# Two graph attention layers on one core: first layer masked on TensorE with GpSimd codes and per-tile projection; second layer with VectorE scores and an fp32 mixture

### What does this kernel compute?

```python
def L0(hidden, adj, W, b):          # W: 4 x 128, b: 4
    e = einsum('knd,md->knm', hidden[None] * W[:, None], hidden) + b[:, None, None]
    e = leaky_relu(e, 0.2)
    alpha = where(adj == 1, e[0], NEG)      # entries 2, 3, 4 would take e[1], e[2], e[3]
    return softmax(alpha, axis=-1) @ hidden
def L1(input, adj, W, a):           # W: 128 x 128, a: 256 x 1
    h = input @ W
    e = (h @ a[:128, 0])[:, None] + (h @ a[128:, 0])[None, :]
    e = where(adj > 0, leaky_relu(e, 0.2), NEG)
    return elu(softmax(e, axis=1) @ h)
h = maximum(layernorm(x), 0);  x = x + L0(h, adj, W0, b0)
h = maximum(layernorm(x), 0);  x = x + L1(h, adj, W1, a1)
```

### Which lines change?

In the first layer GpSimd makes all of a tile's codes in one instruction, and TensorE adds the mask in all four quarters; VectorE's `add_mask` and its share of the codes go (for tile 0 alone VectorE makes the codes). `columns` goes: VectorE now normalizes a finished tile inside `close`, and TensorE transposes it and projects it at once by the weight with two score columns beside it (`turn_u`, `project_u`); the products are kept in fp32 (`hf1`). Between the layers TensorE spreads the column scores over all partitions (`spread_t`), and two fp32 rows `t_b` and `t_b4` are kept. In the second layer there are no logit matmuls and no steep part: VectorE makes a quarter's leaky scores from those rows by one instruction (`leaky`) and adds the code with the row maximum by another (`logits`); a whole quarter of 1024 is transposed into one PSUM tile, ScalarE copies it to SBUF in fp32 (`keep_turned`), and the mixture is one fp32 matmul per 128 rows where there were two fp16 ones; nothing is projected afterwards. The diff is cut to its core.

```diff
+            def to_codes(i, h, pair):
+                pool.wait_ge(L[0].adj[h], (pair + 1) * 16)
                 wait(pool, L[0].z, (i - 1) * QUARTERS)
+                wait(pool, L[0].kept[h], pair * 16)
+                settle(pool, pool_settled)
+                nc.gpsimd.tensor_scalar(code[h][:, :], adj_in[h][:, :], 1, -1, ALU.subtract, ALU.max).then_inc(codes, QUARTERS)
+            pool.wait_ge(turned_low, 2 * GROUPS)
+            to_codes(1, 1, 0)
             with pool.Fori(1, T // 2) as k:
+                to_codes(k * 2, 0, k)
+                to_codes(k * 2 + 1, 1, k)
...
-                        else:
-                            nc.tensor.matmul(dst, t_pick[0:3, :], t_rows[0:3, cols], start=True, stop=False)
-                        if by_pe:
-                            mm = nc.tensor.matmul(dst, far[:, :], code[h][:, cols], start=False, stop=True)
+                        nc.tensor.matmul(dst, g_hi, hT_hi[:, cols], start=True, stop=False)
+                        nc.tensor.matmul(dst, g_hi, hT_lo[:, cols], start=False, stop=False)
+                        nc.tensor.matmul(dst, g_lo, hT_hi[:, cols], start=False, stop=False)
+                        mm = nc.tensor.matmul(dst, far[:, :], code[h][:, cols], start=False, stop=True)
                     mm.then_inc(S.z, 1)
...
+                        if there(i - 2) and q == 3:
+                            pe.wait_ge(u_ready, i - 1)
+                            turn_u(one_u[:, :], ov[h]).then_inc(u_turned, 1)
+                        if there(i - 3) and q == 0:
+                            pe.wait_ge(u_kept, i - 2)
+                            project_u(ov[1 - h]).then_inc(projected, 1)
...
+            def spread_t():
+                pe.wait_ge(t_ready, 1)
+                for g in range(GROUPS):
+                    for b in range(CB):
+                        t = g * CB + b
+                        mm = nc.tensor.transpose(t_bank(g)[:, b * P:(b + 1) * P], t_col[:, t:t + 1].to_broadcast([P, P]),
+                                                 ident[:, :])
+                    mm.then_inc(t_spread, 1)
...
+            def layer1():
+                S = L[1]
+                def turn(i, h, q):
+                    pe.wait_ge(S.probs, i * QUARTERS + q + 1)
+                    if is_stage(i, 0) and q < 2:
+                        pe.wait_ge(t_kept_a, GROUPS)
+                    wait(pe, S.block, i * QUARTERS + q - 1)
+                    for b in range(QB):
+                        at = q * QW + b * P
+                        mm = nc.tensor.transpose(zp[q % 2][:, b * P:(b + 1) * P], prob[h][:, at:at + P], ident[:, :])
+                    mm.then_inc(S.turned, 1)
+                def mix(i, h, q):
+                    pe.wait_ge(S.block, i * QUARTERS + q + 1)
+                    if is_stage(i, 0):
+                        pe.wait_ge(h1_scaled, q + 1)
+                    if q == 0:
+                        wait(pe, less_ready, i - 1)
+                    for b in range(QB):
+                        t = q * QB + b
+                        mm = nc.tensor.matmul(ov[h][:, 0:D + 1], pT[q][:, b * P:(b + 1) * P], hf1[:, t, 2:H1],
+                                              start=(t == 0), stop=(t == T - 1))
+                    mm.then_inc(S.mixed, 1)
...
+                def keep_turned(i, q):
+                    act.wait_ge(S.turned, i * QUARTERS + q + 1)
+                    wait(act, S.mixed, (i - 1) * QUARTERS + q + 1)
+                    nc.scalar.activation(pT[q], zp[q % 2][:, :], ACT.Copy).then_inc(S.block, 1)
...
-                    ins = nc.vector.tensor_scalar(one_u[:, :], xs[:, bass.ds(j * D, D)], one_col[:, 0:1], 0.0, ALU.subtract, ALU.max)
-                elif step in (3, 4):
-                    settle(dve, spare)
-                    ins = nc.vector.tensor_tensor_reduce(out=product[:, :], in0=one_u[:, :], in1=v1[:, step - 3, :], scale=1.0,
-                                                         scalar=0.0, op0=ALU.mult, op1=ALU.add,
-                                                         accum_out=one_col[:, step - 1:step])
-                elif step == 5:
-                    ins = nc.vector.tensor_copy(u[:, bass.ds(j * D, D)], one_u[:, :])
-                elif step == 6:
-                    ins = nc.vector.tensor_copy(cols[:, bass.ds(j * 4, 4)], one_col[:, :])
-                ins.then_inc(done, 1)
...
-                    dve.wait_ge(S.codes if q else S.codes_first, i + 1)
-                    nc.vector.scalar_tensor_tensor(steep[q % 2][:, :], code[h][:, cols], -NEG, steep[q % 2][:, :],
-                                                   ALU.mult, ALU.add).then_inc(S.masked, 1)
...
+                    elif step == 4:
+                        dve.wait_ge(S.closing, i * CLOSING + 4)
+                        settle(dve, spare)
+                        nc.vector.bn_aggr(one_mv[:, :], stat1[:, :]).then_inc(S.closing, 1)
+                    elif step == 5:
+                        dve.wait_ge(S.closing, i * CLOSING + 5)
+                        nc.vector.tensor_scalar(one_u[:, :], x_rows, one_mv[:, 0:1], 0.0,
+                                                ALU.subtract, ALU.max).then_inc(u_ready, 1)
...
...
+                def keep_u(i, h):
+                    dve.wait_ge(u_turned, i + 1)
+                    nc.vector.tensor_copy(uT[:, :], ov[h][:, 0:P]).then_inc(u_kept, 1)
+                def keep_projected(i, h):
+                    dve.wait_ge(projected, i + 1)
+                    nc.vector.tensor_copy(hf1_flat[:, bass.ds(i * H1, 2 + D)], ov[h][:, 0:2 + D]).then_inc(S.bank_left, 1)
...
+                        if there(i):
+                            logits(i, h, q)
...
+                        if there(i) and q == QUARTERS - 1:
+                            row_max(S, i, h)
                         if there(ti):
                             low_part(ti, tq, 0)
+                        if there(i - 2) and q == 2:
+                            for step in range(3):
+                                close(i - 2, h, step)
+                        if there(ti):
+                            low_part(ti, tq, 1)
+                        if there(i - 2) and q == 2:
+                            for step in range(3, 7):
+                                close(i - 2, h, step)
+                        if there(i - 2) and q == 3:
+                            keep_u(i - 2, h)
+                        if there(i - 3) and q == 0:
+                            keep_projected(i - 3, 1 - h)
+                        if there(i - 1) and q == 0:
+                            keep_row_max(i - 1, 1 - h)
...
+                for g in range(GROUPS):
+                    dve.wait_ge(t_spread, g + 1)
+                    nc.vector.tensor_copy(t_b[:, g * CW:(g + 1) * CW], t_bank(g)).then_inc(t_kept_v, 1)
...
+                def leaky(i, h, q):
+                    if is_stage(i, 0):
+                        dve.wait_ge(t_kept_v, CQ * (q + 1))
+                        dve.wait_ge(t_kept_a, CQ * (q + 1))
+                    wait(dve, S.turned, (i - 2) * QUARTERS + q + 1)
+                    cols = slice(q * QW, (q + 1) * QW)
+                    nc.vector.scalar_tensor_tensor(prob[h][:, cols], t_b[:, cols], nsrow[:, bass.ds(i, 1)], t_b4[:, cols],
+                                                   ALU.max, ALU.add).then_inc(S.leaky, 1)
+                def logits(i, h, q):
+                    dve.wait_ge(S.leaky, i * QUARTERS + q + 1)
+                    if q == 0:
+                        dve.wait_ge(S.adj[h], pairs_before(i, h) + 16)
+                    settle(dve, spare)
+                    v = prob[h][:, q * QW:(q + 1) * QW]
+                    nc.vector.tensor_tensor_reduce(out=v, in0=v, in1=code[h][:, q * QW:(q + 1) * QW],
+                                                   scale=sscale[1][:, :], scalar=LOWEST, op0=ALU.add, op1=ALU.max,
+                                                   accum_out=qmax[h][:, q:q + 1]).then_inc(S.logits, 1)
...
+                    if is_stage(i, 0):
+                        leaky(0, 0, 0)
+                    for q in range(QUARTERS):
+                        zi, zh, zq = step_on(i, h, q)
+                        if there(zi):
+                            leaky(zi, zh, zq)
+                        if there(i - 2) and q == 2:
+                            close(i - 2, h, 0)
                         if there(i):
                             logits(i, h, q)
...
+                            row_max(S, i, h)
+                        if there(i - 2) and q == 2:
+                            close(i - 2, h, 1)
+                            close(i - 2, h, 2)
+                        if there(i - 3) and q == 0:
+                            close(i - 3, 1 - h, 3)
+                        if is_stage(i, 0):
+                            scale_h(q)
...
```

More of the change, by code:

```diff
@@ L87, in two_layer_graph_attention @@
         ones = sb("ones", [P, P], F32)
+        one = sb("one", [P, 1], F32)
         w0all = sb("w0all", [P, KINDS, D], F32)
```

(162 more changed lines are left out.)

461 lines of the change are left out of this document (176 added, 285 removed).

### Where does the old version spend its time?

One profiled execution on the slowest core, in us unless ns is written; L12 is line 12 of the kernel. 1 busy time (PEld: TensorE's weight loads), 2 busy tenths in 40 slices (PEclk: granted clock), 3 DMA queues, 4 the chain that ended last, 5 costly groups with the idle time before them and its releaser, 6 DMA issues.

```text
span 1267.3 us, 24437 instructions
## 1 busy us (share of the span) xinstructions
PE 1040.4 (82%) x7719; PEld 735.8 (58%) x7719; DVE 1084.2 (86%) x1986; ACT 875.5 (69%) x1155; POOL 338.1 (27%) x43
## 2 busy tenths in 40 slices
PE   1477867868768778688687696899999999999998
PEld 0255645645555556455455574477777777777776
DVE  6989999998998998999989985778888888888886
ACT  3476655645646556556456485899999999999996
POOL 4266354453453543544534500000000000000000
PEclk9798888888988888888889797699999999999999
DMA  6345242342432423423324101112222122222210
GB/s 209 116 183 199 114 186 100 139 159 99 164 133 99 182 116 120 178 99 144 154 99 170 63 34 68 68 69 93 83 72 70 70 100 75 71 70 74 100 40 10
DMA packets 23864, 139.26 MB, mean 110 GB/s; under 512 B 3088, under 2 KB 11408, under 8 KB 11536
## 3 DMA queue, kind: packets, MB, share of 16 engines
q1 hardware_dynamic: 23824, 138.75, 29.5%
HBM read 103.09 MB, written 35.65 MB: 109 GB/s over the span
## 4 chain that ended last, share of the span: by engine, by line
PE 58%; DVE 22%; issue 9%; ACT 5%; DVEq 1%; ACTq 0%
PE tp L430 16%; PE ov L445 15%; DVE product L700 15%; PE ov L447 8%; PE zp L421 8%; PE zp L419 6%; DVE pT_lo L820 2%; ACT prob L608 2%; DVE prob L802 2%; ACT pT_hi L614 2%; PE zp L415 2%; PE zp L416 2%; PE zp L417 2%; DVE steep L791 1%; DVE hcat L760 1%
## 5 line engine op out<-in xcount | busy, mean ns | idle before, releaser
L614 ACT ACTIVATE pT_hi<-tp 128x512 f16<-128x512 f32 x512 | 305.6, 597 | 334.8 <-PE tp L430 323.7
L820 DVE TENSOR_TENSOR pT_lo<-tp,pT_hi 128x512 f16<-128x512 f32 x512 | 382.9, 748 | 150.6 <-ACT pT_hi L614 146.0
L430 PE MATMUL tp<-ident,prob 128*128 128x128 f32 x2048 | 333.3, 289 | 153.8 <-DVE pT_lo L820 153.7
L350 POOL TENSOR_SCALAR code<-adj_in 128x3072 bf16<-128x3072 int32 x32 | 336.8, 10524 | 386.9 <-DVE steep L791 333.6
L445 PE MATMUL ov<-hcat,pT_hi 128*128 128x257 f16 x2048 | 404.9, 289 | 4.0 <-DVE pT_lo L820 3.7
L447 PE MATMUL ov<-hcat,pT_lo 128*128 128x129 f16 x2048 | 387.4, 228 | 0.0
L430 PEld LDWEIGHTS tp<-ident,prob 128*128 128x128 f32 x2048 | 248.8, 149 | 201.9 <-DVE pT_lo L820 145.5
L802 DVE CUSTOM_DVE_ANT_0 prob<-zp,steep,sscale 128x1024 f32<-128x1024 f32 x256 | 326.1, 1274 | 3.7 <-ACT steep L602 2.9
L608 ACT ACTIVATE prob<-prob,negmax 128x1024 f32<-128x1024 f32 x256 | 291.9, 1140 | 2.0 <-DVE negmax L809 2.0
L445 PEld LDWEIGHTS ov<-hcat,pT_hi 128*128 128x128 f16 x2048 | 209.2, 102 | 40.8 <-DVE pT_lo L820 6.0
L447 PEld LDWEIGHTS ov<-hcat,pT_lo 128*128 128x128 f16 x2048 | 212.0, 103 | 4.4
(11 more groups left out here) (99 smaller groups left out, 491.5 us busy)
## 6 DMA issues: line engine op xcount, KB each, us to landing
adj_in<-in_adj_dram SPq DMA_DIRECT2D x32, 2048.0 KB, 9.1
codes_kept<-code SPq DMA_DIRECT2D x32, 1024.0 KB, 4.8
code<-codes_kept SPq DMA_DIRECT2D x32, 1024.0 KB, 4.8
xs<-in_x_dram SPq DMA_DIRECT2D x4, 512.0 KB, 8.0
out_dram<-res SPq DMA_DIRECT2D x32, 64.0 KB, 1.6
w0all<-in_L_gnn_W_dram SPq DMA_DIRECT2D x1, 256.0 KB, 4.1
w1s<-in_L_gnn_W_dram SPq DMA_DIRECT2D x1, 64.0 KB, 8.0
bias<-in_L_gnn_b_dram SPq DMA_DIRECT2D x1, 2.0 KB, 4.8
```

Of the source, the lines that this page charges most:

```text
L350: nc.gpsimd.tensor_scalar(code[h][:, QW:N], adj_in[h][:, QW:N], 1, -1, ALU.subtract, ALU.max).then_inc(L[0].codes, 1)
L430: mm = nc.tensor.transpose(tp[c][:, b * P:(b + 1) * P], prob[h][:, at:at + P], ident[:, :])
L614: nc.scalar.activation(pT_hi[m % RING][:, :], tp[c][:, :], ACT.Copy).then_inc(S.hi, 1)
L820: nc.vector.tensor_tensor(pT_lo[m % RING][:, :], tp[c][:, :], pT_hi[m % RING][:, :], ALU.subtract).then_inc(S.lo, 1)
```

### What were the times without the change?

| what | before |
|---|---|
| median of three runs (lowest, highest) | 1273.35 us (1270.21, 1277.92) |
| span of the profiled execution | 1267.3 us |
| TensorE busy (share of the span) | 1040.4 us (82%) |
| VectorE busy | 1084.2 us (86%) |
| ScalarE busy | 875.5 us (69%) |
| GpSimd busy | 338.1 us (27%) |
| 400 to 500 us, first layer: TensorE busy, granted clock | 77.71 us, 0.85 |
| 900 to 1000 us, second layer: TensorE busy, granted clock | 100.00 us, 1.00 |
| 900 to 1000 us, second layer: VectorE, ScalarE busy | 81.37 us, 91.47 us |
| mean of one ScalarE instruction: steep part (1024), exponential (1024), fp16 half (512) | 1.11, 1.14, 0.60 us |
| mean of one VectorE `low_part` (512), both layers; 800 to 1000 us alone | 0.75 us; 0.69 us |

### Did it help?

The kernel now needs 3.0% more time.

The changed kernel takes 1311.67 us (1311.22 to 1312.70) where the kernel before takes 1271.78 us in the same comparison: 1.0297 times as long, with a 95% interval of 1.0257 to 1.0337. The forecast was 1070 us.

A forecast was written before the change was run, and what follows sets the result against it. The prediction took VectorE to stand in the first layer's way and TensorE to be full in the second, with VectorE setting the pace afterwards. 1273 - 112 (first layer) - 90 (second) gave about 1070 us, range 995 to 1160 us.

The forecast's parts named there:

- VectorE's wait for GpSimd: First layer, kernel before: VectorE's product of two SBUF operands took 6.62 us, started while GpSimd's 10.52 us instruction ran.
- the first layer's 21.5 us tile: First layer, kernel before: about 21.5 us a tile, no engine full, TensorE busy 78% of the time.
- the tile of the first layer falls to 18 us: First layer: the tile was put at 18 us, 32 times 3.5 us or 112 us saved.
- about 3 us of closing: First layer: VectorE's closing work on a tile, about 3 us of its some 13.5 us.
- 16.8, a figure that no row gave: First layer: TensorE, with two more masked quarters, about 16.8 us a tile at full clock.
- the allowance for a lower clock: First layer: the tile put at 18 us, above TensorE's 16.8, because the clock will not be full all the time.
- the second layer falls from 14.4 to 11.6 us a tile: Second layer: TensorE full at about 14.4 us; afterwards VectorE sets the pace near 11.6 us, 90 us saved.
- VectorE's small copies might wait for GpSimd: First layer, rival: copies between SBUF tiles wait about 11 us a tile for GpSimd's 14 us instruction; chance of slower 0.06.
- unproven: First layer: the tensor-scalar preparing a finished tile took 0.28 us with GpSimd idle, so beside GpSimd its time was unproven.
- The price of the tile: First layer, rival: a tile takes 24.5 us, 96 us more in all; chance of slower 0.06.
- that of the second layer too pessimistic: Second layer, rival: fp32 weight loads hold the gain to 40 us, ending near 1330 us; chance of slower 0.06.

### Why was the prediction wrong?

The main cause of the measured time is one wait in the first layer. VectorE's tensor-scalar on a finished tile, from one SBUF tile to another, comes 2.2 us behind the start of GpSimd's 13.97 us code instruction and stands until that ends, 11.8 us instead of 0.29. With that instruction alone replaced by a scalar-tensor-tensor of the same result, whose second tensor is a block of zeros in PSUM, the kernel took 971.39 us; with the tensor-scalar kept and GpSimd started behind it, 971.92 us. With half of the codes left out GpSimd's instruction became 6.89 us shorter, the wait became 6.89 us shorter too, and the kernel took 1105.82 us in its one run. So the wait costs 1311.67 - 971.39 = 340 us, and the rest of the change saves some 300 us against before (0.763 times its time).

Point by point:

- *That VectorE's wait for GpSimd lies behind the first layer's 21.5 us tile, and that the change drops the product that waited.* The trace of before agrees, with the product at 15% of the chain that ended last, though no run took that wait alone away; and the product did go. But the change put another waiting form in its place and lengthened what it waits for from 10.52 to 13.97 us.
- *That the tile of the first layer falls to 18 us, because VectorE, ScalarE and GpSimd have 13.5 to 14.0 us of work and TensorE 16.8.* This is the step that failed. The sum added the tensor-scalar among "about 3 us of closing" at its duration with GpSimd idle, 0.28 us, and the wait behind GpSimd stood in no term of it. The tile took 28.4 us. Without the wait it takes 16.3 us, with TensorE 99.4% busy at full clock, so the work was sized well (16.2 us of TensorE against 16.8, a figure that no row gave; 12.5 of VectorE against 13.5) and the allowance for a lower clock was not needed. The kernel without the wait, 971 us, even lies below the forecast range of 995 to 1160 us.
- *That the second layer falls from 14.4 to 11.6 us a tile, 90 us saved.* The mechanism was right, the size a little low: the stretch got 106.6 us shorter, and 866 transpositions and matmuls in 100 us, at 96 a tile, are 11.1 us a tile. TensorE (97.5% busy) and VectorE (96.4%) meet there.
- *That VectorE's small copies might wait for GpSimd, with a tile of 24.5 us and an end near 1330 us.* This named the right mechanism and the wrong instruction: the one-element copies ran inside GpSimd's instruction at 0.15 and 0.14 us. The tensor-scalar was called unproven, and the whole was given 6 chances in 100. The price of the tile was too low, since it added the wait to VectorE's own work, and that of the second layer too pessimistic, so that the total came near the measured time by luck: two errors offset each other. TensorE's next instruction is the transposition of what the waiting instruction makes, and VectorE's low parts and maxima stand behind the wait as well, so TensorE stood idle for 9.9 us and ScalarE, which waits for TensorE, for 12.3; the wait adds to the tile, not to one engine: 16.3 + 11.5 = 27.8 of the measured 28.4 us.

The wait itself: 332.4 us in 32 instructions, less 32 x 0.29, is 323 us, or 28 waits of 11.5 us. The other 17 us of the 340, 0.6 us for each wait, may be the cost of the stretch behind it in which TensorE runs at half clock (0.50 from 417 to 421 us, where a pair of mixing matmuls starts every 0.32 us instead of 0.17); no run separates the two.

The trace of before held signs of it that were not read. These are its instructions by source line (minimum, median and maximum in ns):

```profile
L697 DVE TENSOR_SCALAR one_u<-xs,one_col x32: 275/280/289, 110.0 to 775.8; 128x128 f32 x24, 128x128 f32<-128x128 f32 x8
...
L704 DVE COPY u<-one_u x32: 215/1987/1990, 121.8 to 777.3; 128x128 f32 x24, 128x128 f32<-128x128 f32 x8
...
L885 DVE TENSOR_SCALAR code<-adj_in x32: 678/684/1407, 39.4 to 735.7; 128x1024 bf16<-128x1024 int32 x32
...
L845 DVE TENSOR_SCALAR part<-ov,rinv x32: 339/341/350, 828.1 to 1262.2; 128x128 f32<-128x128 f32 x32
...
L854 DVE COPY aggT<-ov x32: 280/282/292, 831.7 to 1263.4; 128x128 f32<-128x128 f32 x32
```

All but L885 have 128 elements a partition. The copy within SBUF takes 215 ns at best and the copy out of PSUM 282; the tensor-scalar within SBUF 280 and the one out of PSUM 341. Both forms within SBUF are shorter by 61 to 67 ns, about the time of half their elements (VectorE's low parts take 688 ns for 512 elements and the copy out of PSUM 282 for 128, which gives 1.06 ns an element and 68 ns for 64). Read so, both move two elements at a time. By itself the difference could also be a fixed cost of reading PSUM; but the tensor-scalar of the codes (L885), within SBUF, took 684 ns for 1024 elements, where a low part took 688 for 512. And the copy (median 1987 ns) was already seen to wait: in the tile whose GpSimd instruction ended at 332.50 us it ended at 332.58. By its absolute 280 ns the tensor-scalar looks like the PSUM copy, and that comparison of unlike forms hid it. The Trainium skill, "SBUF — State Buffer", section "Who interferes with whom", says that copies and tensor-scalars can enter a mode in which they take a pair of access ports that VectorE shares with GpSimd, and that whoever issues first has the pair for the whole instruction while the other is blocked. The trace agrees: the tensor-scalar ended at 416.57 us, GpSimd at 416.50. The same section of the Trainium skill says that a VectorE instruction with at most one SBUF input, outside that mode, does not contend with GpSimd, and the instruction put in its place, 0.349 us at most, agrees. The mode as such is not in the trace; what the runs show is which forms waited.

### What carries over to other kernels?

Before work moves to GpSimd, list every VectorE instruction that will fall inside GpSimd's longer instruction, and compare the duration of each within SBUF with that of the same form out of PSUM: one that is shorter within SBUF is a candidate to wait for the rest of GpSimd's instruction. So is one that reads two tensors from SBUF, as the product of the kernel before did. Price such a wait as an addition to the tile, not to VectorE's work, when another engine's next instruction needs the waiting instruction's result, or one that stands behind it in VectorE's order. The cure can be small: a form with one tensor in PSUM, or one more condition that starts GpSimd behind the instruction; each gave back 340 us here.

### What did the runs show of the hardware that was not expected?

- A product of two SBUF operands, in the kernel before, was let go ahead of GpSimd's end: it began at 323.43 and took 6.62 us, to 330.05, while GpSimd ran from 321.98 to 332.50; all 27 long ones ended 2.44 or 2.45 us ahead. The tensor-scalar of the changed kernel was held to the end, 0.07 us behind it, with GpSimd's full instruction of 13.97 us and with the 7.08 us one that makes half of the codes. So forms differ in how long they are held, by 2.5 us. The section of the Trainium skill cited above gives the pair to whoever issues first for the whole instruction, which fits the tensor-scalar and not the product; here the measurement decides.
- A scalar-tensor-tensor with both tensors in SBUF waited for GpSimd too (three times in the kernel before, 3.3 to 3.7 us instead of 1.22); with one of them in PSUM it did not (0.35 us, twice in each of 28 tiles of the changed kernel).
- Copies of one element a partition, fp32 within SBUF, did not wait: 0.141 to 0.148 us in the kernel with the PSUM operand, where the copy of the variance falls inside GpSimd's instruction in 28 of 32 tiles and that of the row maximum in 30.
- GpSimd's own instruction did not become longer beside VectorE: 13.97 us with the wait and without it.
